# Two attention layers of a graph network: the ring of gathered key and value rows gets four halves in place of two

## The chip, the cores and the metric
The kernel runs on one core of a Trainium2 chip. The metric is the device time of one execution in microseconds. The kernel before takes 4377.9 us, the median of three runs from 4374.25 to 4385.65.

## The reference
Nodes: 3125, with 128 features each. Edges: 53125, sorted by their destination. Four blocks follow one another, each with a layer norm and ReLU ahead of it and its result added to x: a plain sum over neighbours, two relational convolutions with eight edge types, a normalised convolution, and two attention layers. The change touches the attention layers:
```python
def _transformer_conv(x, src, dst, wq, bq, wk, bk, wv, bv, ws, bs, heads, ch):
    q = (x @ wq + bq).reshape(n, heads, ch)
    k = (x @ wk + bk).reshape(n, heads, ch)
    v = (x @ wv + bv).reshape(n, heads, ch)
    alpha = jnp.einsum('ehc,ehc->eh', q[dst], k[src]) / jnp.sqrt(jnp.float32(ch))
    alpha = _segment_softmax(alpha, dst, n)
    msg = v[src] * alpha[:, :, None]
    out = jax.ops.segment_sum(msg, dst, num_segments=n).reshape(n, heads * ch)
    return out + x @ ws + bs
...
h = _transformer_conv(x, src, dst, ..., HEADS, HID)    # 4 heads of 32
h = jax.nn.relu(h)
out = _transformer_conv(h, src, dst, ..., 1, OUT)      # 1 head of 128
```

## The kernel before
**Stages.** The stages are named `sum`, `rel0`, `rel1`, `gcn`, `att0` and `att1`. The edges are cut into 416 tiles of 128. A step is one tile against one block of 128 nodes; two steps with the same block make a couple. A *half* is eight steps, and each attention layer has 58 halves (`HALVES_A`).

**One attention layer.** A projection first computes queries, keys, values and a skip term for the 25 node blocks (L725, L732, L1156 to L1159). SyncE writes keys and values of all nodes to a table in device memory, a row of 256 floats a node. Then come the 58 halves. For a half:
- ScalarE copies the eight columns of source indices to `idx` (L594), two halves ahead of their use.
- GpSimd issues eight indirect DMAs (L456). Each gathers 128 rows of the table, 128 KB, to one slot of `ring_kv`. The ring has 16 slots: two halves of eight.
- VectorE makes one-hot matrices of the destinations (L967), TensorE transposes them (L753) and picks the queries with them (L760), through a copy by ScalarE (L570).
- VectorE multiplies queries and gathered keys (L1180, twice) and sums over a head's channels (L1184). These are the logits.
- TensorE transposes the logits (L767, L770), VectorE finds running maxima (L1192, L1196, L1198), TensorE turns them back (L780), VectorE subtracts them (L1204), ScalarE takes the exponential (L603).
- VectorE weighs the gathered values (L1217). It is the last to read the ring half, and counts `rhs_made`.
- TensorE multiplies the one-hot matrices with the weighed rows (L790). ScalarE scales the sums (L583), and VectorE merges them into the accumulator (L1225 to L1277), one to two halves later.

**What sets the order.** Each engine runs its own instructions in the order written, and semaphores tie the engines together. `ev(name)` is a semaphore, `at(name, count)` the value that it has after `count` events of that stage. A stage's halves run in a loop on the engine itself: `skewed` writes the first two halves out and loops over the others, two in a body. GpSimd's condition for half `h` of an attention layer is that its indices are there and that the half that used the same slots is weighed:
```python
pool.wait_ge(ev(ph + ".idx_made"), at(ph + ".idx_made", h + 1))
pool.wait_ge(ev(ph + ".rhs_made"), at(ph + ".rhs_made", h - 1))
```
VectorE waits for each of the eight gathers by a semaphore of its own (`gath[s]`), ahead of L1180.

**Memory.** `H` and `Y` hold 25 blocks of 128 features in each partition. In an attention layer H is read by the projection (L483). Y is written after the last half (L1368), and H after that (L1373).

Of the kernel before, what the change touches and what calls it, by code (L numbers as in the profile page):

```python
# [13 lines left out]
I32 = mybir.dt.int32  # L14
# [27 lines left out]
HALVES_B = -(-STEPS_B // H8)  # L42
assert NT % 2 == 0 and HALVES_A % 2 == 0 and HALVES_B % 2 == 1
# [33 lines left out]
def gnn_kernel(nc, x, src, dst, xe, ety, w1, root, bias1, bng, bnb, w2, b2, g2, be2,  # L77
# [3 lines left out]
    with ctx:  # L81
# [20 lines left out]
        srcA = sb("srcA", [P, SA + 2 * H8], I32)  # L102
# [5 lines left out]
        idx = sb("idx", [P, 2, H8], I32)  # L108
# [16 lines left out]
        ring_kv = rings[:, 0:4096].rearrange("p (s f) -> p s f", s=16)  # L125
        ring_oh = rings[:, 4096:6144].rearrange("p (s f) -> p s f", s=16)
        oh_t = rings[:, 6144:7168].rearrange("p (s f) -> p s f", s=8)
# [120 lines left out]
        PRIME = 2  # L248
# [34 lines left out]

        def edge_rows_seen(ph, i, par):
            return 16 * (rounds_before(ph, par, ["rel0", "rel1"]) + i)
# [57 lines left out]
        def _(sp):  # L343
            full = (NCH - 1) * P
            for a, arr in enumerate((dst, src, ety)):
                v = arr.rearrange("(t p) -> t p", p=2 * P)
                sp.dma_start(couple_i[:, a, 0, :], v[0:P, :]).then_inc(ev(f"couples.in{2 * a}"), 16)
            sp.wait_ge(ev("couples.zeroed"), at("couples.zeroed", 1))
            for a, arr in enumerate((dst, src, ety)):
                v = arr.rearrange("(t p) -> t p", p=2 * P)  # L350
                sp.dma_start(couple_i[0:NC - P, a, 1, :], v[P:NC, :]).then_inc(ev(f"couples.in{2 * a + 1}"), 16)
            sp.wait_ge(ev("rows.zeroed"), at("rows.zeroed", 1))
            for a, arr in enumerate((dst, src, ety)):
                v = arr.rearrange("(t p) -> t p", p=P)
                sp.dma_start(row_i[:, a, 0:NCH - 1, :], v[0:full, :].rearrange("(c t) p -> t c p", t=P)).then_inc(ev(f"rows.in{2 * a}"), 16)
                sp.dma_start(row_i[0:NTREST, a, NCH - 1, :], v[full:NT, :]).then_inc(ev(f"rows.in{2 * a + 1}"), 16)
# [39 lines left out]
            for r in range(R):  # L396
                sp.dma_start(inv_tab.rearrange("a (b q r n) -> (a r) b q n", b=NB, q=P // WB, r=R)[r], invT[:, r, :].rearrange("b (q n) -> b q n", q=P // WB))\
                  .then_inc(ev(f"inv_stored{r}"), 16)
# [33 lines left out]
        @block.gpsimd  # L432
        def _(pool):
            kw = dict(allow_small_or_imprecise_dtypes=True)
            for t, pattern, cm in ((iota[:, :], [[1, SB]], 0), (iota_p[:, :], [[1, 1]], 1), (iota_key[:, :, :], [[KEYSTEP, R], [1, WB]], 0), (tile_no[:, :], [[P, NCH]], 1)):
                nc.gpsimd.iota(t, pattern=pattern, base=0, channel_multiplier=cm, **kw).then_inc(ev("iotas"), 1)
            for ph in PHASES:
                att = ph in ("att0", "att1")
                table, ring = (kv_tab, ring_kv) if att else (h_tab, ring_g)
                pool.wait_ge(ev(ph + ".table"), at(ph + ".table", 16))  # L440
                if ph == "rel1":
                    pool.wait_ge(ev(ph + ".table_b"), at(ph + ".table_b", 16))

                if att:
                    pool.wait_ge(ev(ph + ".step_done"), at(ph + ".step_done", 16))

                def half(h, i, par):
                    pool.wait_ge(ev(ph + ".idx_made"), at(ph + ".idx_made", h + 1))
                    if att:
                        pool.wait_ge(ev(ph + ".rhs_made"), at(ph + ".rhs_made", h - 1))  # L450
                    else:
                        pool.wait_ge(ev(ph + ".step_done"), at(ph + ".step_done", H8 * h + H8))
                    pool.sem_inc(ev("pool_turns"), 1)
                    for k in range(H8):
                        s = par * H8 + k
                        nc.gpsimd.indirect_dma_start(  # L456
                            out=ring[:, s, :], out_offset=None, in_=table,
                            in_offset=bass.IndirectOffsetOnAxis(ap=idx[:, par, k:k + 1], axis=0)).then_inc(gath[s], 16)
                halves(pool, halves_of[ph], half)
# [3 lines left out]
        def _(act):  # L463
# [47 lines left out]
            for r in range(R):  # L511
                act.wait_ge(ev(f"inv_stored{r}"), at(f"inv_stored{r}", 16))
# [40 lines left out]
            for l, ph in enumerate(("att0", "att1")):  # L553
# [5 lines left out]
                prep = gather_indices(ph, srcA)  # L559
# [28 lines left out]
                def half(h, i, par):  # L588
# [5 lines left out]
                    act.activation(idx[:, par, :], srcA[:, bass.ds(H8 * h + 2 * H8, H8)], ACT.Copy).then_inc(ev(ph + ".idx_made"), 1)  # L594
# [14 lines left out]
                prep(0, 0, 0)  # L609
                prep(1, 0, 1)  # L610
# [32 lines left out]
        def _(pe):  # L643
# [95 lines left out]
            for l, ph in enumerate(("att0", "att1")):  # L739
# [24 lines left out]
                def half(h, i, par):  # L764
# [10 lines left out]
                    transpose_hots(h + 1, 1 - par, 1)  # L775
# [12 lines left out]
                    for k in range(H8):  # L788
                        g, u = k // 2, k % 2
                        nc.tensor.matmul(bank[5 + g // 3][:, (g % 3) * rw:(g % 3 + 1) * rw], ring_oh[:, par * H8 + k, :], rhs[:, k, :],  # L790
                                         start=(u == 0), stop=(u == 1)).then_inc(ev(ph + ".step_done"), 1)

                for j in range(2):
                    transpose_hots(0, 0, j)
# [7 lines left out]
        def _(dve):  # L802
# [10 lines left out]
            v.memset(srcA[:, SA:SA + 2 * H8], 0).then_inc(dve_done, own.up())  # L813
# [9 lines left out]
            for k in range(6):  # L823
                dve.wait_ge(ev(f"rows.in{k}"), at(f"rows.in{k}", 16))
# [306 lines left out]
            for l, ph in enumerate(("att0", "att1")):  # L1131
# [42 lines left out]
                def make_logits(h, i, par):  # L1174
# [38 lines left out]
                def weigh_values(h, par):  # L1213
# [3 lines left out]
                    v.tensor_tensor(heads[:, :, :, 0:ch], ring_kv[:, par * H8:par * H8 + H8, D:2 * D].rearrange("p s (a c) -> p s a c", a=nh),  # L1217
# [66 lines left out]
                def half(h, i, par):  # L1284
# [4 lines left out]
                    make_logits(h, i, par)  # L1289
# [45 lines left out]
                    weigh_values(h, par)  # L1335
# [71 lines left out]
```

## Time and profile before
| | us |
|---|---|
| median of three runs | 4377.9 |
| the profiled execution, device time | 4363.1 |
| its span, first to last instruction | 4360.9 |
| TensorE busy | 3078.8 |
| GpSimd busy | 2811.3 |
| VectorE busy | 2781.3 |
| ScalarE busy | 948.2 |
| key and value gathers (L456), 928 of them | 931.1 |

A busy time is the sum of the durations of an engine's instructions; register, branch, semaphore and DMA-issuing instructions are not in it. The attention halves lie from 2876 to 3567 us and from 3640 to 4334 us of the span.

### The profile page before, as it was taken

How to read it: one execution, taken by the hardware profiler on the slowest of the kernel's cores; microseconds unless marked ns; L12 is line 12 of the kernel's file. 1: busy time of each engine (PE TensorE's matmuls, PEld its weight loads, DVE VectorE, ACT ScalarE, POOL GpSimd, SP SyncE). 2: the span in 40 equal slices, each digit the busy share in tenths (PEclk: the TensorE clock that was granted, in tenths of full speed). 3: DMA queues.
4: the chain of work that ended last, by engine and by line, in shares of the span. 5: the costliest groups of instructions: out<-in, count | busy, mean ns of one | idle time of the engine just before them, and what ended most of it. 6: DMA issues, size and time to landing. Idle time of an engine off the chain costs nothing.

```text
span 4360.9 us, 70643 instructions
## 1 busy us (share of the span) xinstructions
PE 3078.8 (71%) x11624; PEld 2034.3 (47%) x11625; DVE 2781.3 (64%) x8816; ACT 948.2 (22%) x3461; POOL 2811.3 (64%) x2904
## 2 busy tenths in 40 slices
PE   5888876777877787778756666376776756677765
PEld 5777763333333333333434333245555544555554
DVE  5222226777776777777622222568888876878887
ACT  0000003222223222222100000034444432222222
POOL 3777765777772777777067777346676644666674
PEclk7555555666567666666755555579888887888898
DMA  2111113333334433333321111123333322232232
GB/s 68 52 53 52 52 49 107 105 104 105 103 105 149 124 104 104 103 104 99 116 62 53 51 52 51 30 85 88 89 91 89 89 61 86 87 89 87 86 94 74
DMA packets 293361, 365.74 MB, mean 84 GB/s; under 512 B 65818, under 2 KB 228052, under 8 KB 290260
## 3 DMA queue, kind: packets, MB, share of 16 engines
q0 software_dynamic: 107520, 250.80, 20.8%
q1 hardware_dynamic: 185812, 114.62, 8.5%
q8 instruction: 10, 0.16, 0.0%
q14 instruction: 19, 0.16, 0.0%
HBM read 350.35 MB, written 14.81 MB: 84 GB/s over the span
## 4 chain that ended last, share of the span: by engine, by line
POOL 34%; issue 20%; PE 17%; DMA 12%; DVE 10%; ACT 4%; DVEq 2%; POOLq 1%; SPq 0%; ACTq 0%; PEldq 0%
POOL rings L456 34%; DMA rings<-h_table,idx 8%; PE bank L696 5%; DMA rings<-kv_table,idx 3%; PE bank L790 3%; PE bank L710 2%; ACT arena L583 2%; PE bank L732 1%; PE bank L632 1%; DVE arena L1217 1%; PE bank L760 1%; PE bank L753 1%; DVE arena L957 1%; DVE rings L1180 1%; DVEq L334 1%
## 5 line engine op out<-in xcount | busy, mean ns | idle before, releaser
L456 POOL DMA_INDIRECT rings<-h_table,idx x1968 | 1878.9, 955 | 896.3 <-issue 748.1
L456 POOL DMA_INDIRECT rings<-kv_table,idx x928 | 931.1, 1003 | 614.3 <-issue 349.3
L696 PE MATMUL bank<-rings 128*128 128x256 f32 x2080 | 1031.7, 618 | 312.0 <-ACT rings L524 144.0
L957 DVE TENSOR_TENSOR arena<-bank,arena 128x256 f32 (+2 forms) x1504 | 575.9, 383 | 988.3 <-PE bank L632 444.7
L632 PE MATMUL bank<-rings 128*128 128x128 f32 x1856 | 723.0, 494 | 328.0 <-DMA rings<-h_table,idx 262.2
L696 PEld LDWEIGHTS bank<-rings 128*128 128x128 f32 x2080 | 472.7, 276 | 870.0 <-DVE arena L957 707.1
L632 PEld LDWEIGHTS bank<-rings 128*128 128x128 f32 x1856 | 468.3, 313 | 525.6 <-DMA rings<-h_table,idx 376.0
L524 ACT ACTIVATE rings<-rings 128x128 f32<-128x128 f32 x1040 | 321.2, 309 | 820.8 <-DVE rings L1032 809.9
L1032 DVE TENSOR_TENSOR rings<-rings 128x128 f32<-128x128 f32 x1040 | 310.2, 298 | 197.2 <-DMA rings<-h_table,idx 178.5
L760 PE MATMUL bank<-arena,rings 128*128 x1888 | 310.9, 315 | 151.7 <-ACT rings L570 151.7
L1028 DVE TENSOR_SCALAR rings<-iota_key,locB 128x256 f32<-128x256 f32 x1040 | 405.7, 390 | 8.6 <-PEq L621 8.6
L967 DVE TENSOR_TENSOR rings<-iota,locA 128x256 f32<-128x256 f32 x936 | 398.1, 427 | 2.0 <-PEq L621 0.8
L790 PE MATMUL bank<-arena,rings 128*128 128x137 f32 (+1 forms) x1856 | 320.1, 340 | 111.1 <-DVE arena L1217 59.3
L790 PEld LDWEIGHTS bank<-arena,rings 128*128 128x128 f32 x1856 | 294.8, 242 | 134.2 <-issue 74.4
L760 PEld LDWEIGHTS bank<-arena,rings 128*128 128x128 f32 x1888 | 263.1, 216 | 193.1 <-issue 193.1
L477 ACT ACTIVATE idx<-srcA 128x8 int32 (+1 forms) x120 | 24.8, 208 | 1174.2 <-PE bank L637 576.3
L583 ACT ACTIVATE arena<-bank,fl 128x33 f32<-128x33 f32 (+1 forms) x1160 | 251.3, 346 | 12.6
L1180 DVE TENSOR_TENSOR rings<-bank,rings 128x512 f32<-128x512 f32 x232 | 156.4, 686 | 139.7 <-DMA rings<-kv_table,idx 139.7
L637 PEld LDWEIGHTS bank<-arena,rings 128*128 128x128 f32 x928 | 225.8, 333 | 0.0
L637 PE MATMUL bank<-arena,rings 128*128 x928 | 199.8, 326 | 0.0
L753 PE MATMUL bank<-ident,rings 128*128 128x128 f32 x944 | 169.4, 309 | 23.9 <-DVE rings L967 21.2
L594 ACT ACTIVATE idx<-srcA 128x8 int32 (+1 forms) x116 | 24.2, 209 | 640.1 <-PE bank L770 596.9
(188 smaller groups left out, 2575.2 us busy)
## 6 DMA issues: line engine op xcount, KB each, us to landing
rings<-in_edge_attr SPq DMA_DIRECT2D x1040, 64.0 KB
rings<-h_table,idx POOLq DMA_INDIRECT x1968
rings<-inv_table SPq DMA_DIRECT2D x22, 1024.0 KB, 7.4
rings<-kv_table,idx POOLq DMA_INDIRECT x928
kv_table<-arena SPq DMA_DIRECT2D x2, 3200.0 KB, 10.9
h_table<-H SPq DMA_DIRECT2D x2, 1600.0 KB, 7.4
inv_first<-inv_table SPq DMA_DIRECT2D x2, 1024.0 KB, 7.7
h_table<-arena SPq DMA_DIRECT2D x1, 1600.0 KB, 7.1
```

Of the source, the lines that this page charges most:

```text
L456: nc.gpsimd.indirect_dma_start(out=ring[:, s, :], out_offset=None, in_=table, in_offset=bass.IndirectOffsetOnAxis(ap=idx[:, par, k:k + 1], ...
L524: act.activation(ring_xe[:, s, :], ring_xe[:, s, :], ACT.Relu).then_inc(ev(ph + ".msg_made"), 1)
L583: ins = act.activation(part_all[:, (par * H4 + k) * aw + a * (ch + 1):(par * H4 + k) * aw + (a + 1) * (ch + 1)], bank[5 + k // 3][:, (k % ...
L632: last = nc.tensor.matmul(sums[:, 0:D], ring_oh[:, s, :], ring_g[:, s, :], start=(u == 0), stop=(u == 1))
L637: nc.tensor.matmul(sums[:, D:D + R], ring_oh[:, s, :], rel_hot[:, bass.ds(H8 * h + 2 * g + u, 1), :].rearrange("p a r -> p (a r)"), start= ...
L696: nc.tensor.matmul(bank[k][:, 0:SEG], ring_xe[:, s, :], ring_oh2[:, s, :], start=True, stop=True)\
L760: last = nc.tensor.matmul(bank[2 + j][:, k * P:(k + 1) * P], oh_t[:, 4 * j + k, :], qt[:, bass.ds(blks[2 * j + k // 2] * D, D)], start=Tru ...
L790: nc.tensor.matmul(bank[5 + g // 3][:, (g % 3) * rw:(g % 3 + 1) * rw], ring_oh[:, par * H8 + k, :], rhs[:, k, :], start=(u == 0), stop=(u ...
L957: v.tensor_tensor(a, bank[(per * par + k) % 8][:, 0:width], a, ALU.add).then_inc(ev(ph + ".added"), 1)
L967: v.tensor_tensor(ring_oh[:, s:s + 2, :], iota[:, 0:P].rearrange("p (a f) -> p a f", a=1).broadcast_to([P, 2, P]), locA[:, bass.ds(H8 * h ...
L1028: v.tensor_scalar(ring_oh2[:, s, :], iota_key[:, :, :].rearrange("p r n -> p (r n)"), locB[:, bass.ds(step, 1)], None, ALU.is_equal)\
L1032: v.tensor_tensor(ring_xe[:, s, :], ring_g[:, s, :], ring_xe[:, s, :], ALU.add).then_inc(ev(ph + ".msg_sum"), 1)
```

## The change
The ring of gathered rows gets four parts (`quarters`) of eight slots each: two in `rings`, as before, and one each at the head of H and of Y. GpSimd gathers half `h` when half `h - 4` is weighed. ScalarE prepares the indices four halves ahead, and `idx` has four parts. The loops of all engines over the halves have four halves in their body and 14 passes in place of two and 28. The one-hot ring stays at two halves. Eight semaphores of gathers are added for each new quarter; for that, those of some loads in the set-up are merged, so that one wait for the sum of their counts stands where there was one wait each. `PRIME`, a constant that all counts of a few semaphores start from, goes from 2 to 4. The order of the arithmetic stays.
```diff
...
+QA = 4
+assert (HALVES_A - 2) % QA == 0
...
-        srcA = sb("srcA", [P, SA + 2 * H8], I32)
+        srcA = sb("srcA", [P, SA + QA * H8], I32)
...
-        idx = sb("idx", [P, 2, H8], I32)
+        idx = sb("idx", [P, QA, H8], I32)
...
-        ring_kv = rings[:, 0:4096].rearrange("p (s f) -> p s f", s=16)
+        quarters = [rings[:, 0:2048], rings[:, 2048:4096], H[:, :, :].rearrange("p b f -> p (b f)")[:, 0:2048],
+                    Y[:, :, :].rearrange("p b f -> p (b f)")[:, 0:2048]]
+        ring_kv = [t.rearrange("p (s f) -> p s f", s=H8) for t in quarters]
         ring_oh = rings[:, 4096:6144].rearrange("p (s f) -> p s f", s=16)
+        ring_hot = [ring_oh[:, 8 * (q % 2):8 * (q % 2) + 8, :] for q in range(QA)]
...
-                return hv + 2 * (stage in ATTS)
+                return hv + QA * (stage in ATTS)
...
-        PRIME = 2
+        PRIME = 4
...
+        kv_in = [gath[0:H8], gath[H8:2 * H8]] + [[ev(f"gathered{q}_{k}") for k in range(H8)] for q in (2, 3)]
+
+        def kv_seen(ph, r, q):
+
+            before = rounds_before("att0", q) if q < 2 else 0
+            return 16 * (before + ATTS.index(ph) * ((HALVES_A + QA - 1 - q) // QA) + r + 1)
...
-            body(0, 0, 0)
-            body(1, 0, 1)
-            with eng.Fori(1, HALVES_A // 2) as i:
-                body(2 * i, i, 0)
-                body(2 * i + 1, i, 1)
+            body(0, 0, 0, 0)
+            body(1, 0, 1, 1)
+            with eng.Fori(0, (HALVES_A - 2) // QA) as i:
+                for j in range(QA):
+                    body(QA * i + 2 + j, i + (2 + j) // QA, j % 2, (2 + j) % QA)
...
-                sp.dma_start(couple_i[:, a, 0, :], v[0:P, :]).then_inc(ev(f"couples.in{2 * a}"), 16)
+                sp.dma_start(couple_i[:, a, 0, :], v[0:P, :]).then_inc(ev("couples.in"), 16)
...
-            for r in range(R):
-                sp.wait_ge(ev(f"inv_stored{r}"), at(f"inv_stored{r}", 16))
+            sp.wait_ge(ev("inv_stored"), at("inv_stored", 16 * R))
...
-                if att:
-                    pool.wait_ge(ev(ph + ".step_done"), at(ph + ".step_done", 16))
-
                 def half(h, i, par):
                     pool.wait_ge(ev(ph + ".idx_made"), at(ph + ".idx_made", h + 1))
-                    if att:
-                        pool.wait_ge(ev(ph + ".rhs_made"), at(ph + ".rhs_made", h - 1))
-                    else:
-                        pool.wait_ge(ev(ph + ".step_done"), at(ph + ".step_done", H8 * h + H8))
...
+                def kv_half(h, r, par, q):
+                    pool.wait_ge(ev(ph + ".idx_made"), at(ph + ".idx_made", h + 1))
+                    pool.wait_ge(ev(ph + ".rhs_made"), at(ph + ".rhs_made", h - QA + 1))
+                    pool.sem_inc(ev("pool_turns"), 1)
+                    for k in range(H8):
+                        nc.gpsimd.indirect_dma_start(
+                            out=ring_kv[q][:, k, :], out_offset=None, in_=kv_tab,
+                            in_offset=bass.IndirectOffsetOnAxis(ap=idx[:, q, k:k + 1], axis=0)).then_inc(kv_in[q][k], 16)
+
+                if ph in ATTS:
+                    pool.wait_ge(ev(ph + ".step_done"), at(ph + ".step_done", 16))
+                    skewed(pool, kv_half)
+                else:
+                    halves(pool, halves_of[ph], half)
...
-                prep = gather_indices(ph, srcA)
+
+                def first_indices(q):
+                    act.wait_ge(ev(ph + ".step_done"), at(ph + ".step_done", 16))
+                    act.activation(idx[:, q, :], srcA[:, H8 * q:H8 * q + H8], ACT.Copy).then_inc(ev(ph + ".idx_made"), 1)
...
-                def half(h, i, par):
+                def half(h, r, par, q):
...
-                    act.activation(idx[:, par, :], srcA[:, bass.ds(H8 * h + 2 * H8, H8)], ACT.Copy).then_inc(ev(ph + ".idx_made"), 1)
+                    act.activation(idx[:, q, :], srcA[:, bass.ds(H8 * h + QA * H8, H8)], ACT.Copy).then_inc(ev(ph + ".idx_made"), 1)
...
-                prep(0, 0, 0)
-                prep(1, 0, 1)
+                for q in range(QA):
+                    first_indices(q)
...
-                def transpose_hots(h, par, j):
+                def transpose_hots(h, r, q, j):
 
                     pe.wait_ge(ev(ph + ".hot_made"), at(ph + ".hot_made", H4 * h + 2 * j + 2))
                     for k in range(4):
-                        last = nc.tensor.transpose(bank[j][:, k * P:(k + 1) * P], ring_oh[:, par * H8 + 4 * j + k, :], ident[:, :])
+                        last = nc.tensor.transpose(bank[j][:, k * P:(k + 1) * P], ring_hot[q][:, 4 * j + k, :], ident[:, :])
...
-                def half(h, i, par):
+                def half(h, r, par, q):
+                    ahead = (h + 1, r + (q + 1) // QA, (q + 1) % QA)
...
-                    transpose_hots(h + 1, 1 - par, 0)
+                    transpose_hots(*ahead, 0)
...
-            for k in range(6):
-                dve.wait_ge(ev(f"couples.in{k}"), at(f"couples.in{k}", 16))
+            dve.wait_ge(ev("couples.in"), at("couples.in", 6 * 16))
...
-                            dve.wait_ge(gath[par * H8 + 4 * j + k], gathers_seen(ph, i + 1, par))
+                            dve.wait_ge(kv_in[q][4 * j + k], kv_seen(ph, r, q))
                         v.tensor_tensor(prod[:, 4 * j:4 * j + 4, :], bank[2 + j][:, :].rearrange("p (s f) -> p s f", s=4),
-                                        ring_kv[:, par * H8 + 4 * j:par * H8 + 4 * j + 4, 0:D], ALU.mult).then_inc(dve_done, own.up())
+                                        ring_kv[q][:, 4 * j:4 * j + 4, 0:D], ALU.mult).then_inc(dve_done, own.up())
...
-                def weigh_values(h, par):
+                def weigh_values(h, q):
 
                     heads = rhs[:, :, 0:aw].rearrange("p s (a c) -> p s a c", a=nh)
                     dve.wait_ge(ev(ph + ".exped"), at(ph + ".exped", h + 1))
-                    v.tensor_tensor(heads[:, :, :, 0:ch], ring_kv[:, par * H8:par * H8 + H8, D:2 * D].rearrange("p s (a c) -> p s a c", a=nh),
+                    v.tensor_tensor(heads[:, :, :, 0:ch], ring_kv[q][:, :, D:2 * D].rearrange("p s (a c) -> p s a c", a=nh),
...
-                    make_logits(h, i, par)
+                    make_logits(h, r, q)
...
-                    weigh_values(h, par)
+                    weigh_values(h, q)
...
```

## Rows read from the trace of the kernel before
**Rows 1.** Timeline of VectorE: start, duration (us), operation; first and last weighing of each layer.
```profile
2898.45 1.23 DVE L1217 TENSOR_TENSOR arena<-rings,arena 128x1024 f32<-128x1024 f32 x1 [1.07 <-ACT arena L603]
...
3565.75 1.23 DVE L1217 TENSOR_TENSOR arena<-rings,arena 128x1024 f32<-128x1024 f32 x1 [0.15 <-DVE arena L1275]
3660.96 1.23 DVE L1217 TENSOR_TENSOR arena<-rings,arena 128x1024 f32<-128x1024 f32 x1
...
4333.85 1.23 DVE L1217 TENSOR_TENSOR arena<-rings,arena 128x1024 f32<-128x1024 f32 x1 [0.15 <-DVE arena L1277]
```
**Rows 2.** By stretch: length; busy PE, PEld, DVE, ACT, POOL (count); clock; DMA share, GB/s.
```profile
2933.22:3541.76 608.54, 428.51 (x2706) 355.15 (x2706) 537.00 (x1976) 259.38 (x1198) 422.31 (x416) 0.87 0.31 89
3695.16:4310.26 615.10, 428.04 (x2706) 339.56 (x2704) 500.49 (x1768) 169.41 (x574) 413.40 (x417) 0.86 0.30 89
...
4019.45:4029.74 10.29, 6.97 (x54) 5.47 (x52) 9.52 (x34) 3.21 (x13) 6.45 (x7) 1.00 0.26 76
4029.74:4043.70 13.96, 9.46 (x54) 7.28 (x52) 9.69 (x35) 3.34 (x13) 9.48 (x10) 0.76 0.35 103
```
**Rows 3.** Timeline of VectorE and GpSimd in att0, one turn of a ring half.
```profile
3202.89 1.23 DVE L1217 TENSOR_TENSOR arena<-rings,arena 128x1024 f32<-128x1024 f32 x1 [0.15 <-DVE arena L1275]
...
3204.90 0.94 POOL L456 DMA_INDIRECT rings<-kv_table,idx  x1 [1.34 <-DVE arena L1217]
...
3212.44 1.42 POOL L456 DMA_INDIRECT rings<-kv_table,idx  x1 [0.30 <-issue]
...
3214.17 0.96 POOL L456 DMA_INDIRECT rings<-kv_table,idx  x1 [0.30 <-issue]
...
3217.22 0.69 DVE L1180 TENSOR_TENSOR rings<-bank,rings 128x512 f32<-128x512 f32 x1 [0.94 <-DMA rings<-kv_table,idx]
...
3226.10 1.23 DVE L1217 TENSOR_TENSOR arena<-rings,arena 128x1024 f32<-128x1024 f32 x1 [0.15 <-DVE arena L1275]
```
**Rows 4.** What the key and value gathers waited for (us, times), and who waited for them.
```profile
  DVE arena L1217: 168.7, 82
...
  DVE rings L1180: 139.7, 86
```
**Rows 5.** Timeline of VectorE: halves whose gathered rows were there, att0 and att1.
```profile
3296.09 1.23 DVE L1217 TENSOR_TENSOR arena<-rings,arena 128x1024 f32<-128x1024 f32 x1 [0.15 <-DVE arena L1275]
...
3306.76 1.23 DVE L1217 TENSOR_TENSOR arena<-rings,arena 128x1024 f32<-128x1024 f32 x1 [0.15 <-DVE arena L1275]
...
4019.45 1.23 DVE L1217 TENSOR_TENSOR arena<-rings,arena 128x1024 f32<-128x1024 f32 x1 [0.15 <-DVE arena L1277]
...
4029.74 1.23 DVE L1217 TENSOR_TENSOR arena<-rings,arena 128x1024 f32<-128x1024 f32 x1 [0.15 <-DVE arena L1277]
```
**Rows 6.** Timeline of att1: a half at full clock, then one partly at half clock.
```profile
4028.57 0.16 DVE L1204 TENSOR_TENSOR fl<-fl,bank 128x8 f32<-128x8 f32 x1 [0.32 <-PE bank L780]
...
4042.52 0.16 DVE L1204 TENSOR_TENSOR fl<-fl,bank 128x8 f32<-128x8 f32 x1 [1.71 <-PE bank L780]
```
**Rows 7.** DMA queues (packets, MB, share): whole execution; 2900 to 2935 us; 2940 to 3560 us.
```profile
q14 instruction: 19, 0.16, 0.0%
...
q0 software_dynamic: 1129, 3.11, 30.7%
q8 instruction: 2, 0.03, 0.4%
q14 instruction: 2, 0.02, 0.2%
...
q0 software_dynamic: 20214, 55.21, 30.7%
```
**Rows 8.** DMA issues with KB each and median us from issue to landing.
```profile
arena<-in_L_gnn_w_q SPq DMA_DIRECT2D x2, 64.0 KB, 1.8
...
rows<-in_L_gnn_gamma SPq DMA_DIRECT2D x1, 64.0 KB, 4.1
...
arena<-in_src SPq DMA_DIRECT2D x1, 16.0 KB, 2.6
```

More of the change, by code:

```diff
@@ L350, in _ @@
                 v = arr.rearrange("(t p) -> t p", p=2 * P)
-                sp.dma_start(couple_i[0:NC - P, a, 1, :], v[P:NC, :]).then_inc(ev(f"couples.in{2 * a + 1}"), 16)
+                sp.dma_start(couple_i[0:NC - P, a, 1, :], v[P:NC, :]).then_inc(ev("couples.in"), 16)
             sp.wait_ge(ev("rows.zeroed"), at("rows.zeroed", 1))
@@ L354, in _ @@
                 v = arr.rearrange("(t p) -> t p", p=P)
-                sp.dma_start(row_i[:, a, 0:NCH - 1, :], v[0:full, :].rearrange("(c t) p -> t c p", t=P)).then_inc(ev(f"rows.in{2 * a}"), 16)
-                sp.dma_start(row_i[0:NTREST, a, NCH - 1, :], v[full:NT, :]).then_inc(ev(f"rows.in{2 * a + 1}"), 16)
+                sp.dma_start(row_i[:, a, 0:NCH - 1, :], v[0:full, :].rearrange("(c t) p -> t c p", t=P)).then_inc(ev("rows.in"), 16)
+                sp.dma_start(row_i[0:NTREST, a, NCH - 1, :], v[full:NT, :]).then_inc(ev("rows.in"), 16)
             sp.wait_ge(ev("x.zeroed"), at("x.zeroed", 1))
@@ L397, in _ @@
                 sp.dma_start(inv_tab.rearrange("a (b q r n) -> (a r) b q n", b=NB, q=P // WB, r=R)[r], invT[:, r, :].rearrange("b (q n) -> b q n", q=P // WB))\
-                  .then_inc(ev(f"inv_stored{r}"), 16)
+                  .then_inc(ev("inv_stored"), 16)
             store_table("rel0", H[:, :, :], h_tab, "ln1.ready")
             sp.wait_ge(ev("list1.made"), at("list1.made", 1))
-            for r in range(R):
-                sp.wait_ge(ev(f"inv_stored{r}"), at(f"inv_stored{r}", 16))
+            sp.wait_ge(ev("inv_stored"), at("inv_stored", 16 * R))
             load_edge_rows("rel0")
@@ L437, in _ @@
             for ph in PHASES:
-                att = ph in ("att0", "att1")
-                table, ring = (kv_tab, ring_kv) if att else (h_tab, ring_g)
                 pool.wait_ge(ev(ph + ".table"), at(ph + ".table", 16))
@@ L456, in half @@
                         nc.gpsimd.indirect_dma_start(
-                            out=ring[:, s, :], out_offset=None, in_=table,
+                            out=ring_g[:, s, :], out_offset=None, in_=h_tab,
                             in_offset=bass.IndirectOffsetOnAxis(ap=idx[:, par, k:k + 1], axis=0)).then_inc(gath[s], 16)
-                halves(pool, halves_of[ph], half)
+                def kv_half(h, r, par, q):
[11 more added lines that the diff above has]
+                    halves(pool, halves_of[ph], half)
         @block.scalar
@@ L510, in _ @@
                 zero_chunk("rel0", c)
-            for r in range(R):
-                act.wait_ge(ev(f"inv_stored{r}"), at(f"inv_stored{r}", 16))
+            act.wait_ge(ev("inv_stored"), at("inv_stored", 16 * R))
             for c in range(NCK):
@@ L771, in half @@
                     last.then_inc(ev(ph + ".logT"), 1)
-                    transpose_hots(h + 1, 1 - par, 0)
+                    transpose_hots(*ahead, 0)
                     blks = registers(pe, blkA, h + 1, NB, H4)
                     pick_queries(h + 1, 0, blks)
-                    transpose_hots(h + 1, 1 - par, 1)
+                    transpose_hots(*ahead, 1)
                     pe.wait_ge(ev(ph + ".max_made"), at(ph + ".max_made", h + 1))
@@ L789, in half @@
                         g, u = k // 2, k % 2
-                        nc.tensor.matmul(bank[5 + g // 3][:, (g % 3) * rw:(g % 3 + 1) * rw], ring_oh[:, par * H8 + k, :], rhs[:, k, :],
+                        nc.tensor.matmul(bank[5 + g // 3][:, (g % 3) * rw:(g % 3 + 1) * rw], ring_hot[q][:, k, :], rhs[:, k, :],
                                          start=(u == 0), stop=(u == 1)).then_inc(ev(ph + ".step_done"), 1)
                 for j in range(2):
-                    transpose_hots(0, 0, j)
+                    transpose_hots(0, 0, 0, j)
                 blks = registers(pe, blkA, 0, NB, H4)
@@ L812, in _ @@
             v.memset(locA[:, SA:SA + H8], FAR).then_inc(dve_done, own.up())
-            v.memset(srcA[:, SA:SA + 2 * H8], 0).then_inc(dve_done, own.up())
+            v.memset(srcA[:, SA:SA + QA * H8], 0).then_inc(dve_done, own.up())
             v.memset(blkA[:, CA:CA + H4], 0).then_inc(dve_done, own.up())
@@ L819, in _ @@
                 v.memset(groups[:, 3, g:g + 1], float(group_size(g))).then_inc(dve_done, own.up())
-            for k in range(6):
-                dve.wait_ge(ev(f"couples.in{k}"), at(f"couples.in{k}", 16))
+            dve.wait_ge(ev("couples.in"), at("couples.in", 6 * 16))
             v.tensor_copy(couple_f[:, :, :, :], couple_i[:, :, :, :]).then_inc(dve_done, own.up())
-            for k in range(6):
-                dve.wait_ge(ev(f"rows.in{k}"), at(f"rows.in{k}", 16))
+            dve.wait_ge(ev("rows.in"), at("rows.in", 6 * 16))
             v.tensor_copy(row_f[:, :, :, :], row_i[:, :, :, :]).then_inc(dve_done, own.up())
@@ L1172, in _, with make_logits @@
                 begin(ph)
-                def make_logits(h, i, par):
+                def make_logits(h, r, q):
                     for j in range(2):
@@ L1282, in sums_merged, with half @@
                     dve.sem_inc(ev(ph + ".added"), 1)
-                def half(h, i, par):
+                def half(h, r, par, q):
                     early = h if isinstance(h, int) else 2
                     own.at(start + (0, FIRST, FIRST + SECOND + (h - 2) * PER)[min(early, 2)])
-                    make_logits(h, i, par)
+                    make_logits(h, r, q)
                     if early == 0:
```

1 line of the change is left out of this document (added).

## The prediction
> **What bounds the kernel now.** I began with the page. Its chain of work goes through GpSimd's gathers (L456) more than through any other line, but most of them belong to the other layers; the change touches only the two attention layers. The timeline of their weighings places them [rows 1]: in att0 the first L1217 starts at 2898.45 us and the 58th at 3565.75, in att1 at 3660.96 and 4333.85. With 57 steps between, a half takes 667.30/57 = 11.71 us in att0 and 672.89/57 = 11.81 in att1. The table by stretch shows that no engine fills these stretches: VectorE is busy 537 of 609 us, GpSimd 422, TensorE 429 [rows 2]. So a loop of waits sets the pace, and the timeline of one half shows it [rows 3]. L1217 (start 3202.89) is the last reader of its ring half; GpSimd begins the next gathers for that half at 3204.90, after a wait that L1217 ended; the eighth ends at 3215.13; VectorE's second multiplication L1180 waits for the data until 3217.22; the next weighing of this half is at 3226.10. That is 2.01 + 10.23 + 2.09 + 8.88 = 23.21 us for two halves, 11.6 for one: the ring has two halves, so its turn is shared by two. The waits seen from both sides agree: L1180 waits 139.7 us for gathered rows in 86 places, GpSimd waits 168.7 us for L1217 in 82 [rows 4].
>
> What is the pace without that loop? VectorE shows it where data is there already. In att0 two weighings lie 3306.76 - 3296.09 = 10.67 us apart with no wait for a gather; in att1 4029.74 - 4019.45 = 10.29 [rows 5]. GpSimd's pace comes from its means: 422.31/416 = 1.015 us a gather in att0 and 413.40/417 = 0.991 in att1 [rows 2], and 0.30 between two [rows 3]; eight make 10.5 and 10.3 to 10.4 us. The two engines are close: 10.67 VectorE and 10.5 GpSimd in att0, 10.3 and 10.4 in att1.
>
> **The change part by part.** *The ring.* GpSimd now waits for the weighing four halves back, not two. The turn of 23.2 us is shared by four halves, 5.8 us each, and binds no more. What is late next is VectorE in att0 and GpSimd in att1, by less than 0.2 us a half. Taking 10.70 and 10.40: att0 gains 57 x (11.71 - 10.70) = 58 us, att1 57 x (11.81 - 10.40) = 80 us. The two new quarters lie in H and Y, which nobody uses while the ring runs: H is read last by the projection ahead of the ring, Y is written after it. No queue has to be emptied for that.
>
> *The indices.* Four copies of 128x8 stand ahead of the loop in place of two, each a small operation on ScalarE, and they end before the key and value table has landed. In the loop there is one a half, as before. Nothing is queued behind a new wait: no engine gets one that it did not have.
>
> *Semaphores.* Six waits each at L824 and L821, eight in ScalarE and in SyncE fall to one. They stand in the set-up, where the engines wait for the slowest of these DMAs anyway: zero to 1 us. I take zero.
>
> *TensorE's clock.* [...] The transposes end late, and L1204 waits 1.71 us for the transposed maxima in place of 0.32 [rows 6]: 1.4 us. [...]
>
> *The loop body.* This is the part with no row of its own. The loop now has four halves in its body and 14 passes. In the program of before VectorE's body holds 181 instructions in att0 and 168 in att1 (registers and waits counted), TensorE's 242; they become about 360, 334 and 480. An engine's instructions come by DMA. In 35 us around the first pass of att0's loop there are two packets of each instruction queue; in the 620 us after it there is none [rows 7]. So the body of now is loaded once and kept. [...] Whether 360 are kept no row shows. If not, VectorE has to load the top of the loop again at each of the 14 branches back. The nearest price is a DMA of 16 KB, 2.6 us from issue to landing; the cheapest DMA of this kind takes 1.8, the dearest small one 4.1 [rows 8]. Of one load up to 1.2 us can lie beside the last L1217, so it costs 0.6 to 4.1 us, and where two follow one another up to 8 us; a gain is excluded, since nothing is removed. I take one load of 2.5 us a pass, nearest to the 16 KB row.
>
> [...]
>
> **The cases.** *Forecast, a stall per pass (chance 0.58).* Four halves of att0 take 4 x 10.67 + 2.5 = 45.2 us against 4 x 11.71 = 46.8: 14 x 1.6 = 22 us saved. In att1 TensorE idles in the stall and its clock falls again, so 4 x 10.29 + 2.5 + 1.4 = 45.1 against 47.2: 14 x 2.1 = 30 us. The profiled execution of before took 4363.1 us (span 4360.9), 15 under the median 4377.9. So 4363 - 52 = 4311 there, and 4325 as a median.
>
> *Rival 1, the body is kept (0.31).* Then 58 + 80 = 138 us go: 4225 on the profiled execution, 4240 as a median. For it: nothing in the trace shows a kept body pushed out. If GpSimd's gathers lengthen, because they now never pause while VectorE works (single ones take 1.42 us [rows 3]), and both layers settle at 10.9, the gain is 46 + 52 = 98 us and the median 4280.
>
> *Rival 2, slower (0.09).* The mechanism is the same, but several loads follow one another, since all blocks behind the top have gone as well, or TensorE's body of 480 is reloaded too. The place is the branch back. The gain without a stall is 46.8 - 42.7 = 4.1 us a pass in att0 and 47.2 - 41.2 - 1.4 = 4.6 in att1; from 4.4 us a pass on the change loses. At 7 us, within the bound of two loads, att0 loses 14 x 2.9 = 41 and att1 14 x 2.4 = 34 us: 4453 as a median. Against it: the queue of started VectorE work covers part of each load.
>
> *Rival 3, it doesn't do what it says (0.02).* If gathers were held back by something other than the weighing, nothing would move: 4378. The 168.7 us with L1217 as the releaser speak against it.
>
> **How the numbers follow.** About 0.3% of this kernel, 13 us, is what a measurement can tell from no change. Predicted is the likeliest case, 4325. The range runs from 4238, rival 1, to 4395, the forecast's case with a stall of 5 us; about one in ten is left out on each side, the extreme of rival 1 below and rival 2 above. The forecast's own range, stalls of 1.5 to 4 us, is 4297 to 4367. Faster by over 0.3%: all of rival 1 and most of the forecast (stalls up to 3.9 us), 0.81. Within 0.3%: rival 3 and stalls of 3.9 to 4.9 us, 0.10. Slower: 0.09.
>
> **What would show it.** Right in the first step: L1217's starts 10.3 to 10.7 us apart inside a pass, GpSimd's wait on L1217 near zero, L1180 hardly waiting for gathers. The stall: every fourth half longer by 2 to 3 us, VectorE idle with no releaser at the top of the loop, and some 14 to 60 more instruction packets per layer inside the loops. If queue 14 stays at some 19 packets and every fourth half is like the others, rival 1 holds. If L1180 still waits in nearly every half, the pace of gathering was taken too low. The prediction is wrong outright if GpSimd's gathers grow past 1.46 us apart, which alone gives back 11.7 us a half.

## The result and the profile after

The changed kernel takes 4337.57 us (median of 4 runs, 4335.45 to 4340.69), the kernel before, measured beside it, 4380.27 (4 runs, 4374.25 to 4385.65): ratio 0.9903, 95% interval 0.9886 to 0.9921. Forecast were 4325, a ratio of 0.988.

From the page of the profiled execution (4338.46 us): the span; each engine's busy time and instructions; packets and MB of the two instruction queues; the gathers, with count, busy us, mean ns, and idle time before:

```profile
span 4336.6 us, 70399 instructions
...
PE 3057.1 (70%) x11624; PEld 2025.3 (47%) x11625; DVE 2790.6 (64%) x8816; ACT 949.1 (22%) x3465; POOL 2841.1 (66%) x2904
...
q14 instruction: 153, 1.25, 0.1%
q8 instruction: 12, 0.20, 0.0%
...
L468 POOL DMA_INDIRECT rings<-kv_table,idx x480 | 482.8, 1006 | 360.7 <-DMA kv_table<-arena 209.2
```

The gathers are L468 now and the weighing is L1236 (L456 and L1217 before). Queue 14 brings VectorE's instructions: 153 packets, where [rows 7] have 19. (Of the 928 key and value gathers, the line above has the 480 that land in `rings`.) Where the time went is read from the first and the last weighing of each layer, in VectorE's timeline:

```profile
2918.49 1.23 DVE L1236 TENSOR_TENSOR arena<-rings,arena 128x1024 f32<-128x1024 f32 x1 [1.07 <-ACT arena L623]
...
3577.66 1.23 DVE L1236 TENSOR_TENSOR arena<-rings,arena 128x1024 f32<-128x1024 f32 x1 [0.16 <-DVE arena L1294]
3673.56 1.23 DVE L1236 TENSOR_TENSOR arena<-rings,arena 128x1024 f32<-128x1024 f32 x1
...
4309.63 1.23 DVE L1236 TENSOR_TENSOR arena<-rings,arena 128x1024 f32<-128x1024 f32 x1 [0.16 <-DVE arena L1296]
```

659.17/57 = 11.56 us a half in att0 and 636.07/57 = 11.16 in att1, against 11.71 and 11.81 in [rows 1]: 8 + 37 = 45 us gained. The medians differ by 43. The two profiled executions differ by only 25 (4363.1 and 4338.5), because the stages ahead of att0, whose work the change leaves as it was, took 20 us longer in the later one: the first weighing starts at 2918.49 instead of 2898.45. Why they did is not known; it is no effect of the change, and a third execution (e8_after, below) gives the 45 us again.

The gathers' side of the wait, from the view of the tile kv_table (what GpSimd waited for, then who waited for the gathered rows: us, times):

```profile
  DVE arena L1236: 50.0, 24
...
  DVE rings L1199: 32.4, 6
```

[rows 4] had 168.7 us in 82 places and 139.7 in 86. VectorE now waits for gathered rows in six places, all at the start of a layer, and GpSimd's 24 waits delay no reader. What VectorE waits for instead, inside att0 (2940 to 3575 us) and then att1 (3700 to 4290 us): us in total, times, longest:

```profile
DVE rings L1199 <- issue: 27.5, 13, 2.3
DVE fl L1244 <- PE bank L811: 12.3, 20, 0.9
...
DVE rings L1199 <- issue: 28.2, 13, 2.4
DVE fl L1223 <- PE bank L801: 25.3, 53, 1.5
```

"Issue" is a wait that nothing in the trace ends. It stands 13 times in each layer before L1199, the first big instruction behind a branch back; 14 passes have 13 branches. VectorE's timeline shows one of them:

```profile
2962.75 1.23 DVE L1236 TENSOR_TENSOR arena<-rings,arena 128x1024 f32<-128x1024 f32 x1 [0.16 <-issue]
...
2973.41 1.23 DVE L1236 TENSOR_TENSOR arena<-rings,arena 128x1024 f32<-128x1024 f32 x1 [0.16 <-DVE arena L1294]
2976.77 1.29 DVE L1199 TENSOR_TENSOR rings<-bank,H 128x512 f32<-128x512 f32 x2 [2.13 <-issue]
...
2986.57 1.23 DVE L1236 TENSOR_TENSOR arena<-H,arena 128x1024 f32<-128x1024 f32 x1 [0.16 <-DVE arena L1294]
```

One half takes 10.66 us, the next one 13.16: 2.13 of it is the stall, from 2974.64 us (the end of L1236) to 2976.77. The packets of queue 14 say what it is. One begins between 2974 and 2975 us, none from 2975 to 2977, and the next two between 2977 and 2978 and between 2978 and 2980:

```profile
q14 instruction: 1, 0.01, 2.7%
...
q14 instruction: 1, 0.01, 1.9%
...
q14 instruction: 1, 0.01, 2.1%
```

It is so in all 26 stalls: the first packet begins within 0.15 us of the moment at which VectorE falls idle, the second 2.3 us or more after that moment, when VectorE works again. Queues 14 and 8 (TensorE's) in att0 as a whole (2940 to 3575 us):

```profile
q14 instruction: 68, 0.56, 0.3%
q8 instruction: 2, 0.03, 0.0%
```

In att1 (3700 to 4290 us) queue 14 has 66. In these stretches before, it had none. 68/13 = 5.2 packets a pass.

### The profile page after: what moved, and what is told of

It is laid out like the page before. It is cut to its first block and busy times, and to the rows that moved or that the text cites. A ratio compares the mean times of both kernels' runs of the same rounds, so it can differ in the third digit from the quotient of the medians.

```text
span 4336.6 us, 70399 instructions
## 1 busy us (share of the span) xinstructions
PE 3057.1 (70%) x11624; PEld 2025.3 (47%) x11625; DVE 2790.6 (64%) x8816; ACT 949.1 (22%) x3465; POOL 2841.1 (66%) x2904
## 3 DMA queue, kind: packets, MB, share of 16 engines
q14 instruction: 153, 1.25, 0.1%
## 5 line engine op out<-in xcount | busy, mean ns | idle before, releaser
L468 POOL DMA_INDIRECT rings<-kv_table,idx x480 | 482.8, 1006 | 360.7 <-DMA kv_table<-arena 209.2
L811 PE MATMUL bank<-arena,rings 128*128 128x137 f32 (+1 forms) x1856 | 325.0, 343 | 115.6 <-DVE arena L1236 62.7
L811 PEld LDWEIGHTS bank<-arena,rings 128*128 128x128 f32 x1856 | 300.3, 246 | 138.2 <-issue 75.9
L468 POOL DMA_INDIRECT H<-kv_table,idx x224 | 230.4, 1029 | 100.8 <-issue 62.8
L468 POOL DMA_INDIRECT Y<-kv_table,idx x224 | 231.8, 1035 | 74.4 <-issue 65.8
L494 ACT ACTIVATE idx<-srcA 128x8 int32 x116 | 24.2, 209 | 1167.2 <-PE bank L657 577.6
```

What stands on the lines that cost most here:

```text
L468: nc.gpsimd.indirect_dma_start(out=ring_kv[q][:, k, :], out_offset=None, in_=kv_tab, in_offset=bass.IndirectOffsetOnAxis(ap=idx[:, q, k:k ...
```

## The experiments

Two chips were used, one for e1 to e4 and one for e5 to e8. The kernel before took 4356.4 us in the median on the first and 4356.7 on the second, so their times can be compared. The expectations in microseconds were written for a kernel before of 4378 us; the ratios are what to hold them against. "Half" is the distance between the first and the last weighing of a layer over 57, in the profiled execution.

| kernel | median us | ratio to before (95%) | half att0 / att1, us | q14 packets |
|---|---|---|---|---|
| e8_after | 4309.6 | 0.9898 (0.9867 to 0.9929) | 11.55 / 11.20 | 153 |
| e1_pad20 | 4251.1 | 0.9763 (0.9739 to 0.9787) | 11.25 / 10.48 | 24 |
| e2_pad55 | 4274.9 | 0.9817 (0.9793 to 0.9842) | 11.57 / 10.60 | 89 |
| e3_body4_ring2 | 4383.1 | 1.0067 (1.0041 to 1.0092) | 12.05 / 12.02 | 153 |
| e4_body4_ring2_pad20 | 4360.5 | 0.9999 (0.9985 to 1.0014) | 11.73 / 11.97 | 24 |
| e5_maxima_later | 4266.6 | 0.9794 (0.9770 to 0.9817) | 11.23 / 10.87 | 25 |
| e6_idx2 | 4247.2 | 0.9747 (0.9717 to 0.9778) | 11.22 / 10.51 | 24 |
| e7_ring3 | 4251.9 | 0.9766 (0.9735 to 0.9797) | 11.25 / 10.47 | 24 |

**e1_pad20: is the stall a load of instructions?** The trace of the changed kernel records every instruction of VectorE, those for registers and semaphores too: 358 from one branch back to the next in att0 and 331 in att1. A packet of queue 14 carries 8 KB, and from the third packet of a pass to the fourth and from there to the fifth VectorE begins 117 to 132 instructions, 125 on average of the 50 gaps in both layers. A block is what one packet brings; it is taken as 128 instructions here, an estimate from these counts. The times of the packets put the edges of the blocks near instruction 1085 + 128 n, an estimate as well. att0's body begins at 1074 and att1's at 1585, just ahead of an edge each (1085, 1597): both lie in four blocks. Twenty short instructions ahead of the first loop move both bodies past the edge (1094, 1605), and then they lie in three.

```diff
@@ VectorE, ahead of the loop of the first attention layer @@
                 v.memset(mst[:, 0:NB * nh], -BIG).then_inc(dve_done, own.up())
+                for k in range(20 * (l == 0)):
+                    v.memset(small[:, k:k + 1], 0.0).then_inc(dve_done, own.up())
```

> The changed kernel with 20 one-column memsets on VectorE while it waits for att0's table. They do nothing for the result; they move VectorE's two attention loops 20 instructions further in its program. [...] Then the 13 idle times of 2.1 us at the top of each loop go, queue 14 falls from 153 instruction packets to some 20 to 25, and the time falls by 26 x 2.2 = 57 us and by what TensorE's clock gives back, to 4255 to 4285 us. Rival, the idle time belongs to the branch back or to the register loads at the top: nothing changes, 4338 us, 13 idle times a layer.

4251.12 us (4250.26 to 4255.41), 0.976, within what was expected (4255 to 4285 of 4378 is 0.972 to 0.979). Twenty useless instructions made the kernel faster by 58 us, since the changed kernel takes 4309.6 on the second chip (e8). e6 and e7, which have the twenty as well and ran there, are at 4247 and 4252. No wait on issue is left at the branch back (L1201 here), and the whole execution has 24 packets:

```profile
q14 instruction: 24, 0.20, 0.0%
```

So the stall is the loading of a body that isn't kept, and whether it is kept hangs on where it lies. But att0 is at 11.25 us a half, and rival 1 had 10.70 for it. The waits of VectorE in 2920 to 3520 us say what is there instead:

```profile
DVE fl L1246 <- PE bank L811: 23.1, 37, 0.9
```

L1246 (L1244 without the padding) is the first reader of TensorE's products L811. Neighbouring halves show when it waits: first their windows (us; busy PE, PEld, DVE, ACT, POOL with counts; granted clock; DMA share, GB/s), then VectorE's timeline:

```profile
3112.56:3123.78 11.22, 8.39 (x54) 7.15 (x53) 10.24 (x39) 4.95 (x25) 8.78 (x9) 0.85 0.33 94
3123.78:3134.43 10.65, 6.79 (x54) 5.68 (x54) 10.23 (x38) 4.97 (x25) 8.21 (x9) 1.00 0.35 99
3134.43:3146.52 12.09, 9.59 (x55) 7.87 (x55) 10.49 (x39) 5.06 (x25) 9.35 (x10) 0.72 0.34 98
```

```profile
3118.12 0.23 DVE L1246 TENSOR_SCALAR fl<-bank 128x3 f32<-128x3 f32 x2 [0.54 <-PE bank L811]
...
3128.71 0.22 DVE L1246 TENSOR_SCALAR fl<-bank 128x3 f32<-128x3 f32 x2
...
3140.28 0.23 DVE L1246 TENSOR_SCALAR fl<-bank 128x3 f32<-128x3 f32 x2 [0.82 <-PE bank L811]
```

At a granted clock of 1.00 the half takes 10.65 us and L1246 doesn't wait. At 0.72 and 0.85 (0.50 from 3135.20 to 3142.00 us, for one), TensorE is busy 9.59 and 8.39 us with the same work instead of 6.79, its products come late, and the halves take 12.09 and 11.22. Such groups of three or four halves repeat along att0: the 17 halves at a clock of 1.00 take 10.65 us on average, the other 40 take 11.50. No gather wait and no stall of VectorE stands ahead of the fall; in the half before it TensorE was busy 6.79 of 10.65 us.

The 26 stalls of the changed kernel last 27.5 + 28.2 = 56 us, and 58 were gained, but that the two agree is luck. By the table (e8 and e1), att0 gains 57 x 0.30 = 17 us and att1 57 x 0.72 = 41; e6 and e7 show the same split. In att0 a stall costs less than it lasts, because VectorE then meets TensorE's products late less often. In the same 600 us of e8:

```profile
DVE fl L1244 <- PE bank L811: 10.3, 18, 0.9
```

In att1 a stall costs more than it lasts: 41/13 = 3.2 us. TensorE's clock is lower in this layer with the stalls (e8) than without them (e1, whose line stands under e5), 0.88 against 0.96, and TensorE is busy 454 us instead of 415:

```profile
3641.00:4279.00 638.00, 453.94 (x2971) 364.11 (x2969) 548.26 (x1935) 184.85 (x626) 450.30 (x447) 0.88 0.32 93
```

**e2_pad55: one layer moved, the other not.** The same edit with 55 in place of 20. att0's body then lies at 1129 to 1487, again across three edges (1213, 1341, 1469), and att1's at 1640 to 1971, across two.

```diff
-                for k in range(20 * (l == 0)):
+                for k in range(55 * (l == 0)):
```

> The same with 55 memsets. [...] Some 68 instruction packets stay in att0 and none in att1 behind its first pass; the time is 4338 - 13 x 2.2 - the clock's part, 4290 to 4310 us. If the added instructions as such did it (e1), both layers would lose their idle times, 4265 us. If the branch is the cause, 4338 us.

att0 keeps its stalls, att1 has none. VectorE's waits in att0 (2920 to 3550 us), then the packets in it (2930 to 3540) and in att1 (3680 to 4230):

```profile
DVE rings L1201 <- issue: 28.0, 13, 2.3
```

```profile
q14 instruction: 65, 0.53, 0.3%
...
q14 instruction: 1, 0.01, 0.0%
```

More padding than in e1 is slower than less (4274.9 against 4251.1), so it isn't the padding by itself. The ratio, 0.982, is the expected one (4290 to 4310 of 4378 is 0.980 to 0.984). In the three kernels both layers agree with one rule: a body in three blocks is kept, one in four is not, for 358 as for 331 instructions. The rule doesn't hang on the exact edge: every edge from 1075 to 1093 gives these counts for all six bodies. The block can be a little longer or shorter as well: with 126 to 132 instructions edges can still be placed so that the kept bodies lie in three and the others in four.

**e3_body4_ring2 and e4_body4_ring2_pad20: the ring taken back, the long body kept.** GpSimd waits for the weighing two halves back, as in the kernel before; e4 has the 20 memsets too. All else is the changed kernel, indices included.

```diff
-                    pool.wait_ge(ev(ph + ".rhs_made"), at(ph + ".rhs_made", h - QA + 1))
+                    pool.wait_ge(ev(ph + ".rhs_made"), at(ph + ".rhs_made", h - 1))
```

> The changed kernel, but GpSimd waits for the weighing two halves back, as before: bodies of four halves and four quarters of memory, with a turn of two halves. Code loading: the 26 idle times of 2.1 us stay and lie only partly beside the waits for gathers (0.9 us each in att0), so it is slower than before by about 26 x 1.2 = 31 us, 4410 us (between 4390 and 4435). Rival, the longer body costs nothing by itself: 4378 us as before.

> e3 with the 20 memsets of e1: the longer body without its loads and with the turn of two halves. Both theories expect the time of before here, 4378 us (4365 to 4390); the difference from here to e1 is what the ring of four alone is worth, by the prediction's rival 1 up to 138 us. If e1 is at 4265 us, it is 113 us.

e4 is the kernel before again, as expected: 0.9999, with an interval of 0.15%. GpSimd's wait for the weighing and VectorE's for gathers are back, as in [rows 4]:

```profile
  DVE arena L1238: 173.7, 78
...
  DVE rings L1201: 140.6, 79
```

So the body of four halves (when it is kept), the indices and the semaphores are together worth nothing that can be told from zero, and all of the gain of e1 over e4 belongs to the ring: 4360.5 - 4251.1 = 109 us. e3 is slower than before by 0.67%, where 0.73% was expected (4410 against 4378): with a ring of two the reloads cost 4383.1 - 4360.5 = 23 us, with a ring of four 58. In e3 part of a stall lies where VectorE would have waited for a gather anyway: its waits for gathered rows fall to 100.5 us, while its 13 stalls in att0 still take 27.2.

**e8_after: the changed kernel on the second chip**, for a common base, with no edit.

> The changed kernel once more, on the chip of the three that follow. 0.990 of the kernel before; 153 packets on queue 14.

4309.6 us, 0.9898 of before: 47 us, and 11.55 and 11.20 us a half. The stalls of att0 (27.5 us in 13) and the 153 packets are those above.

**e7_ring3 and e6_idx2: how much of the ring is needed, and do the indices matter?** Both start from e1. e7 waits one half less far back, so three quarters of the ring are in use; e6 prepares indices two halves ahead, in two buffers, as the kernel before did.

```diff
@@ e7_ring3, GpSimd @@
-                    pool.wait_ge(ev(ph + ".rhs_made"), at(ph + ".rhs_made", h - QA + 1))
+                    pool.wait_ge(ev(ph + ".rhs_made"), at(ph + ".rhs_made", h - 2))
@@ e6_idx2, set-up, GpSimd, ScalarE @@
-        idx = sb("idx", [P, QA, H8], I32)
+        idx = sb("idx", [P, 2, H8], I32)
...
-                            in_offset=bass.IndirectOffsetOnAxis(ap=idx[:, q, k:k + 1], axis=0)).then_inc(kv_in[q][k], 16)
+                            in_offset=bass.IndirectOffsetOnAxis(ap=idx[:, q % 2, k:k + 1], axis=0)).then_inc(kv_in[q][k], 16)
...
-                    act.activation(idx[:, q, :], srcA[:, bass.ds(H8 * h + QA * H8, H8)], ACT.Copy).then_inc(ev(ph + ".idx_made"), 1)
+                    act.activation(idx[:, par, :], srcA[:, bass.ds(H8 * h + 2 * H8, H8)], ACT.Copy).then_inc(ev(ph + ".idx_made"), 1)
...
-                for q in range(QA):
+                for q in range(2):
                     first_indices(q)
```

> e1 with GpSimd waiting for the weighing three halves back: a turn of three halves. The turn of 23.2 us is shared by three, 7.7 us each, less than VectorE's 10.3 to 10.7: same as e1, 0.976. If the turn's length were more than what the trace of before shows, or single long gathers need the fourth part, between 0.978 and 0.985.

> e1 with the indices prepared two halves ahead in two parts, as in the kernel before, and the ring of four halves. GpSimd then can't gather further ahead than two halves. Theory of the prediction, the ring's turn was what bound and the indices are not needed that early: a gather may begin some 2.5 us into the half two ahead, 18 us before its rows are read, and takes 10.5 + 2; same as e1, 0.976. Rival, the lead of four matters for GpSimd's long gathers: up to 10 us slower, 0.978 to 0.979.

Neither moves the time: 4251.9 and 4247.2 against 4251.1. In e7 GpSimd waits for the weighing 17 times,

```profile
  DVE arena L1238: 22.4, 17
```

(2 times and 2.6 us in e1), and a half still takes 11.25 and 10.47 us. In e6 it never waits for a weighing; it waits for indices, 24.8 us in 21 places, and no reader is later for it. Three quarters do what four do, and indices four halves ahead bring nothing over two.

**e5_maxima_later: can the wait for TensorE's products be filled?** From e1, two pieces of VectorE's work that need nothing from L811, a set of one-hot rows and an addition of sums, are moved ahead of the new maxima, whose first instruction is L1246.

```diff
+                        hot(ph, h + 1, 1 - par, 2)
+                        sums = add_part(h - 2, par, 1, old, sums)
                         new_maxima(h - 1)
                         m = own.count()
-                        hot(ph, h + 1, 1 - par, 2)
                         m = merge_maximum(0, new, m)
-                        sums = add_part(h - 2, par, 1, old, sums)
                         m = merge_maximum(1, new, m)
```

> e1 (20 memsets) with one reordering on VectorE: a one-hot step (L986) and the addition of a part (L1296) stand ahead of the first reader of TensorE's products (L1246), and no longer behind it. In e1 that reader waited 26.2 us in 40 places in att0, in the halves in which TensorE's granted clock fell. Theory, these waits are now the end of the path in att0: 0.42 + 0.29 us more slack takes 15 to 22 us of them, and the time is 0.4% below e1's share of the kernel before, 0.972. Rival, VectorE is full either way, or the merges that now stand back to back wait for one another: the same as e1, 0.976, or 0.1 us a merge more, 0.978.

A miss: 4266.6 us in 6 runs (4260.0 to 4279.1), 15 over e1, and over every run of e7, which has e1's order and ran on the same chip (4248.0 to 4259.4). VectorE's waits in att0 (2920 to 3520 us), then the first instruction of a merge of maxima there (2900 to 3500 us; count, busy us, mean ns, idle before):

```profile
DVE fl L1260 <- DVE mst L1261: 4.0, 24, 0.2
DVE fl L1246 <- PE bank L811: 1.7, 10, 0.2
...
L1260 DVE TENSOR_SCALAR fl<-mst 128x4 f32 x216 | 39.4, 182 | 16.0 <-DVE mst L1261 4.2
```

L1246 waits 1.7 us instead of 23.1, yet a half of att0 takes 11.23 instead of 11.25. In the program each merge waits for the one before it to finish, and the moved work no longer stands between them: VectorE idles 16.0 us ahead of L1260, against 1.1 in e1. So the reordering costs every half something, and this is seen best where TensorE is at full clock. A half of att1 in e1, then one in e5:

```profile
3719.54:3729.89 10.35, 6.98 (x54) 5.47 (x52) 9.57 (x34) 3.22 (x12) 7.91 (x9) 1.00 0.35 101
```

```profile
3685.40:3696.03 10.63, 6.97 (x54) 5.47 (x52) 9.55 (x34) 3.22 (x12) 8.19 (x9) 1.00 0.35 100
```

That is the rival of the expectation: 0.28 us a half, with four merges in it, is 0.07 a merge, where it had 0.1. On the whole att1 got longer, 10.87 instead of 10.48, which is 22 us. Its windows are, for att1 of e1 and then of e5:

```profile
3624.00:4221.00 597.00, 414.62 (x2969) 330.63 (x2969) 543.91 (x1935) 183.38 (x626) 447.63 (x448) 0.96 0.34 99
```

```profile
3630.00:4250.00 620.00, 449.81 (x2969) 365.12 (x2970) 547.17 (x1938) 185.74 (x629) 459.11 (x448) 0.89 0.33 95
```

57 x 0.28 = 16 of the 22 us are the waits between merges. The rest goes with a lower clock: the same 2969 matmuls, at a mean of 0.89 instead of 0.96, keep TensorE busy 449.8 instead of 414.6 us. Whether the order on VectorE lowered the clock is open: one execution of each kernel was profiled, and e5's was the slowest of its six (4279.1). How much of att0's 11.25 us would vanish at full clock is open too. Its halves at 1.00 take 10.65, but GpSimd at 1.05 us a gather (444.26 us for 423 in e1, 2920 to 3520 us) and 0.30 between two needs 10.8 for a half, an estimate, and would be the next limit.

## Why the prediction held, and where it didn't

**The ring frees GpSimd: right.** GpSimd's wait and VectorE's wait for gathers fell as said, and e4 against e1 shows that this is the ring's own doing. On GpSimd's side 50.0 us in 24 places are left, mostly in the second part of a layer, when GpSimd is the full four halves ahead.

**The body of VectorE is not kept: right, and it is the step that the result hangs on.** Rival 1, with a chance of 0.31, was that it is kept; e1 makes it true with 20 instructions and is 58 us faster. The rows couldn't decide this, because what decides is how the body lies to the edges of the blocks, which the prediction didn't ask. To that extent it was luck: by the rule of e1 and e2, with blocks of 128 (the estimate from the trace), a body of 358 instructions is kept in 27 of 128 possible positions and one of 331 in 54, and 20 instructions more ahead of the loop would have made rival 1 true. In all six bodies three blocks were kept and four were not. How VectorE keeps a body, and why it didn't keep four blocks, no run shows.

**The price of a stall: 2.5 us were taken, 2.1 to 2.2 measured**, and 13 times a layer, not 14: 27.5 and 28.2 us instead of 35. What a stall costs is another number: 17/13 = 1.3 us in att0, where it replaces waits for TensorE, and 3.2 in att1, where the prediction had 2.5 + 1.4. The packets are 68 and 66 a layer, above the 14 to 60 expected. They are five a pass, as many as the four blocks of the body (counted with the estimate of 128) and one more, so probably all of the body is fetched again, as rival 2 had it. Yet only the first load shows: in the passes of att0 the packets begin about 0, 2.5, 5.5, 20 and 36 us behind the start of the stall, and VectorE works while the later four come. TensorE's body has 480 instructions in att0 and 486 in att1, and queue 8 has two packets in each of the stretches 2940 to 3575 and 3700 to 4290 us and 12 in all, so it isn't reloaded. Both keep rival 2 (slower) from coming true; a stall never took the 4.4 us that it needed (2.4 at most). What it described is e3, a long body without a longer ring: 0.67% slower.

**att0: 22 us were expected, 8 came.** This is the term that was mis-sized. Four halves were put at 45.2 us and took 4 x 11.56 = 46.2. The stall was cheaper than thought, 1.2 us of four halves in place of 2.5, and the 10.67 us of the pace were 11.25 (e1), 2.3 us more in four halves. That pace was read from one half [rows 5], and the window of that half in the trace of before, which the prediction didn't read, shows a granted clock of 1.00, where the mean of att0 is 0.87 [rows 2]. TensorE's clock was priced in att1 alone [rows 6]. First that half of before, then att0 of the changed kernel (columns as in [rows 2]):

```profile
3296.09:3306.76 10.67, 6.87 (x54) 5.66 (x53) 10.20 (x38) 4.94 (x25) 6.82 (x7) 1.00 0.25 74
```

```profile
2940.00:3560.00 620.00, 439.28 (x2773) 367.80 (x2774) 551.26 (x2023) 268.11 (x1233) 445.14 (x431) 0.86 0.32 92
```

The gather waits have gone and the mean clock stays at 0.86. With the gather's slack gone, TensorE's products are what VectorE meets late. e1 has this bare: 11.25 and not 10.70, 57 x 0.55 = 31 us. By the halves of e4 and e1, the ring alone gains 27 us in att0 and 85 in att1, where rival 1 had 58 and 80.

**att1: 30 us were expected, 37 came.** Four halves take 4 x 11.16 = 44.6 us against 45.1 forecast. With the measured stall of 2.17 the same sum gives 4 x 10.29 + 2.17 + 1.4 = 44.7. Here the clock was counted, at the 1.4 us of [rows 6]. In that half of before the granted clock is 1.00 from 4029.74 to 4035.79 us and 0.50 from 4035.79 to 4042.62. No row showed that it falls with a stall; the runs have 0.88 in att1 with the stalls and 0.96 without. The sum closes partly by luck: without any stall a half takes 10.48 us in e1, not 10.29, 0.8 us more in four halves, and what a stall costs beyond its own length is 3.2 - 2.2 = 1.0 us, not 1.4.

**What was set at nothing:** indices (e6 bears it out) and semaphores. The latter were not tried alone; e4 bounds them together with all the rest at -0.15 to +0.14%. The pace of gathering was read nearly rightly. In the windows of the changed kernel a gather takes 445.14/431 = 1.03 us in att0, where 1.015 was read, and 429.55/429 = 1.00 in att1, where 0.991 was; in e1's att0 it is 1.05. It grew by 1 to 3%; with the 0.30 between two the gathers lie at most 1.35 us apart on average, short of the 1.46 that would have undone the prediction.

The total came out close, 43 to 47 us for 52, because errors in size, the cost of the stalls and the pace between them, stood against each other in both layers. That part is luck.

## What to carry to other kernels

Unrolling a loop to turn a longer ring can take back much of what the ring brings, here 58 of 109 us: count the instructions of each engine's body and compare the packets of its instruction queue before and after, and if they have grown by several a pass, move the body by a few instructions before judging the ring. Size the ring by the turn, too; here three buffers did what four did. Don't take the length of a stall for its cost: here it cost 1.3 us in one layer and 3.2 in the other. When a wait is taken out of a loop, read the pace that is left from the mean of many halves at the clock that stretch really has, not from the best half in the trace.

## What the runs showed of the chip

- VectorE's instructions came in packets of 8 KB (1.25 MB in 153 packets), TensorE's in 16 KB (0.20 MB in 12 packets). In the changed kernel VectorE began 125 instructions on average (117 to 132) from one of the last three packets of a pass to the next. Counted in blocks of 128, an estimate from that, a loop body of VectorE in three blocks was kept and one in four was not, in all six bodies tried, of 358 and 331 instructions (after, e1, e2). TensorE's of 480 and 486 were kept: two packets of queue 8 in 635 us of att0 and two in 590 us of att1.
- Behind each of the 26 branches back of the changed kernel's attention loops VectorE is idle for 2.1 to 2.4 us, while five packets begin in each pass of att0. In e1, with the same branches and 24 packets in all, this wait is not there.
- In att0 of e1 TensorE's granted clock goes from 1.00 to 0.72, 0.85 and back to 1.00 in groups of three or four halves, without any gather wait or load ahead of the fall. In att1 its mean is 0.96 in e1, 0.88 with a stall in every pass (e8), and 0.89 in the one profiled execution of e5.
